# First x projection in the turn's banks, the second behind it; copies and sums on ScalarE, B turned inside z

## The edit

The first x (here B's) projection goes to the banks of `pw`, under the name `px_first`, and the second projection, into `px`, is issued directly behind C's instead of after the sums. ScalarE takes from VectorE the square inside softplus and the four copies from PSUM: dt, its transposed form, the sums and their transposed form; VectorE's maximum stands earlier. The first turn's C taps get a row of `y` as a buffer of their own instead of `u`. The transposes and sums that use `pw` come after the first taps have been read. In every turn B's transposes stand in the middle of the first z projection (ahead of the fifth of its eight steps) instead of before it. Left out below: a new semaphore, the number of softplus steps (12 instead of 13), the order of the copies' semaphore, and the buffer as an argument of the functions for taps, tanh and silu.

```diff
@@ -156,6 +156,7 @@
         po = pd[:, :, :].rearrange("p (r a) n -> p r (a n)", r=2)
+        px_first = pw[:, :, :].rearrange("p (b c) n -> p b (c n)", b=BATCH)
 
...
@@ -442,12 +444,12 @@
 
-            def project_z(m, n_z, n_c):
+            def project_z(m, n_z, n_c, before=None):
                 e.wait_ge(wz_hi_ok, done(m + 1))
                 e.wait_ge(wz_lo_ok, done(m + 1))
                 e.wait_ge(z_ok, done(n_z))
                 e.wait_ge(tapsc, done(3 * n_c))
-                project(pz, wz_hi, wz_lo, steps=STEPS[:-1])
+                project(pz, wz_hi, wz_lo, steps=STEPS[:-1], before=before)
 
@@ -464,22 +466,27 @@
                     before=split_wait).then_inc(pe_dt, 1)
-            project_x(0)
+            e.wait_ge(wx_hi_ok, done(1))
+            e.wait_ge(wx_lo_ok, done(1))
+            project(px_first, wx_hi, wx_lo).then_inc(pe_x, 1)
             project_z(0, 0, 0)
             project_z_end()
+            e.wait_ge(wx_hi_ok, done(2))
+            e.wait_ge(wx_lo_ok, done(2))
+            project(px, wx_hi, wx_lo).then_inc(pe_x, 1)
 
             e.wait_ge(s_par, 16 * 7)
             e.wait_ge(sp, done(NSP))
             for c in range(CH):
                 e.transpose(pd[:, c, :], y[:, 7, c * P:(c + 1) * P], ident).then_inc(pe_dtT, 1)
-            for c in range(CH):
-                e.transpose(pw[:, c, :], y[:, 6, c * P:(c + 1) * P], ident).then_inc(pe_dtT, 1)
-
             e.wait_ge(dt_cp, done(1))
             for c in range(CH):
                 mm = e.matmul(pd[:, c, :], xs[:, c, :], triu, start=True, stop=True)
             mm.then_inc(pe_cum, 1)
-            e.wait_ge(dt_cp, done(2))
+            e.wait_ge(taps, done(3))
+            for c in range(CH):
+                e.transpose(pw[:, c, :], y[:, 6, c * P:(c + 1) * P], ident).then_inc(pe_dtT, 1)
+            e.wait_ge(dt_cp, done(3))
             for c in range(CH):
@@ -540,8 +547,6 @@
 
-            project_x(1)
-
 
@@ -569,14 +574,17 @@
 
-                e.wait_ge(x_ok, done(m0 + 1))
-                e.wait_ge(ms_ok, done(g * CH))
-                e.wait_ge(e2_off, done(n0))
-                e.wait_ge(dt_cp, done(4))
-                for c in range(CH):
-                    mm = e.transpose(pw[:, c, :], xT[:, c * P:(c + 1) * P], ident)
-                mm.then_inc(pe_tb, 1)
-                project_z(m0 + 1, n0, g + 1)
+                def turn_b(b, k):
+                    if (b, k) == (1, 0):
+                        e.wait_ge(x_ok, done(m0 + 1))
+                        e.wait_ge(ms_ok, done(g * CH))
+                        e.wait_ge(e2_off, done(n0))
+                        e.wait_ge(dt_cp, done(4))
+                        for c in range(CH):
+                            mm = e.transpose(pw[:, c, :], xT[:, c * P:(c + 1) * P], ident)
+                        mm.then_inc(pe_tb, 1)
+
+                project_z(m0 + 1, n0, g + 1, turn_b)
                 project_z_end()
...
@@ -723,6 +731,18 @@
                 e.activation(wz_hi[:, :, :], wz_raw[:, :, :], ACT.Copy).then_inc(wz_hi_ok, 1)
+
+            def first_taps_alone():
+
+                e.wait_ge(par_ok, done(2))
+                e.wait_ge(pe_x, done(1))
+                e.activation(u[:, :].rearrange("p (b t) -> p b t", b=BATCH), px_first, ACT.Identity,
+                             bias=convx[:, 0:1, TAPS], scale=convx[:, 0:1, TAPS - 1]).then_inc(tap0, 1)
+                e.wait_ge(h_hi_ok, done(KH))
+                e.wait_ge(h_lo_ok, done(KH))
+                e.wait_ge(pe_z, done(1))
+                e.activation(y[:, 3, :].rearrange("p (b t) -> p b t", b=BATCH), pz[:, :, :], ACT.Identity,
+                             bias=convc[:, 0:1, TAPS], scale=convc[:, 0:1, TAPS - 1]).then_inc(tap0c, 1)
 
...
@@ -847,13 +867,22 @@
             split_x(1)
+            e.wait_ge(dt_exp, done(2))
+            e.wait_ge(sp, done(4))
+            e.activation(y[:, 5, :], y[:, 6, :], ACT.Square).then_inc(sp_sq, 1)
+            first_taps_alone()
             split_z(1)
-            e.wait_ge(par_ok, done(2))
-            first_tap(0, 0)
+            e.wait_ge(pe_dtT, done(CH))
+            e.activation(xs[:, :, :], pd[:, :, :], ACT.Copy).then_inc(dt_cp, 1)
+            e.wait_ge(pe_cum, done(1))
+            e.activation(y[:, 4, :].rearrange("p (c n) -> p c n", n=P), pd[:, :, :], ACT.Copy).then_inc(dt_cp, 1)
+            e.wait_ge(pe_dtT, done(2 * CH))
+            e.activation(dt_tok[:, :, :], pw[:, :, :], ACT.Copy).then_inc(dt_cp, 1)
             tanh_x(0)
-            first_tap_c(0)
-            tanh_c(0)
-            first_tap(1, 1)
+            tanh_c(0, y[:, 3, :])
+            e.wait_ge(pe_cum, done(2))
+            e.activation(a_tok[:, :, :], pw[:, :, :], ACT.Copy).then_inc(dt_cp, 1)
+            first_tap(1, 0)
             split_x(2)
...
@@ -967,14 +996,14 @@
         def _(e):
-            for s in (h_lo_ok, wdt_lo_ok, par_ok, sp, dt_cp, taps, tapsc, x_ok, c_ok, z_ok, btok_ok, g_ok, xs_ok, rec,
+            for s in (h_lo_ok, wdt_lo_ok, par_ok, sp, taps, tapsc, x_ok, c_ok, z_ok, btok_ok, g_ok, xs_ok, rec,
                       gl_ok, y_diag, e2_off, ylo_ok, ylo_early, m_blo, m_flo, ysum_ok, ms_ok, acc_ok, ln_st, ln_mv, ln_ve, ln_ok, m_xlo, m_m1, m_m3,
                       m_m2, m_si, m_g, m_glo, m_r):
                 e.sem_inc(s, 1)
 
-            def add_taps(ps, w, step, base, which):
-
-                u3 = u[:, :].rearrange("p (b t) -> p b t", b=BATCH)
+            def add_taps(into, ps, w, step, base, which):
+
+                u3 = into.rearrange("p (b t) -> p b t", b=BATCH)
                 for i in which:
...
@@ -1130,31 +1159,23 @@
             step(e.scalar_tensor_tensor(t5, v, -1.0, v, ALU.mult, ALU.min))
+            step(e.tensor_scalar(v, v, 0.0, None, ALU.max))
             e.wait_ge(dt_exp, done(2))
             step(e.scalar_tensor_tensor(t6, t7, 1.0, t6, ALU.add, ALU.mult))
-            step(e.tensor_tensor(t5, t6, t6, ALU.mult))
+            e.wait_ge(sp_sq, done(1))
             step(e.tensor_scalar(t7, t5, ATANH[4] / 16.0 ** 5, None, ALU.mult))
             for k in (4, 3, 2, 1):
                 step(e.scalar_tensor_tensor(t7, t7, ATANH[k - 1] / 16.0 ** k, t5, ALU.add, ALU.mult))
             step(e.scalar_tensor_tensor(t6, t7, 1.0, t6, ALU.add, ALU.mult))
-            step(e.tensor_scalar(v, v, 0.0, None, ALU.max))
             step(e.scalar_tensor_tensor(t6, t6, 0.5, v, ALU.mult, ALU.add))
             step(e.tensor_scalar(t7, t6, hv[:, 2:3], -1.0, ALU.mult, ALU.mult))
             assert n_sp == NSP
-            taps_x(0, (0,))
-            e.wait_ge(pe_dtT, done(CH))
-            e.tensor_copy(xs[:, :, :], pd[:, :, :]).then_inc(dt_cp, 1)
-            taps_x(0, (1,))
-            e.wait_ge(pe_dtT, done(2 * CH))
-            e.tensor_copy(dt_tok[:, :, :], pw[:, :, :]).then_inc(dt_cp, 1)
-            e.wait_ge(pe_cum, done(1))
-            e.tensor_copy(v, pd[:, :, :].rearrange("p c n -> p (c n)")).then_inc(dt_cp, 1)
-            taps_x(0, (2,))
-            e.wait_ge(pe_cum, done(2))
-            e.tensor_copy(a_tok[:, :, :], pw[:, :, :]).then_inc(dt_cp, 1)
+            e.wait_ge(tap0, done(1))
+            add_taps(u[:, :], px_first, lambda i: convx[:, 0:1, i], taps, 0, (0, 1, 2))
+            e.wait_ge(tap0c, done(1))
+            add_taps(y[:, 3, :], pz, lambda i: convc[:, 0:1, i], tapsc, 0, (0, 1, 2))
             silu_x(0, 0)
-            taps_c(0)
-            silu_c(0)
+            silu_c(0, y[:, 3, :])
             take_b(0)
...
```

More of the change, by code:

```diff
@@ L217, in build @@
         sp = sem("softplus_step")
+        sp_sq = sem("softplus_square_ready")
         dt_cp = sem("dt_copied")
@@ L305, in build @@
         ATANH = (0.3333333951321416, 0.19999355623542417, 0.14310103703406146, 0.10699280244049751, 0.12196954129740635)
-        NSP = 13
+        NSP = 12
         @block.sync
@@ L338, in _ @@
             e.wait_ge(wdt_hi_ok, done(1))
-            e.wait_ge(dt_cp, done(3))
+            e.wait_ge(dt_cp, done(2))
             e.dma_start(acum_scr, y[:, 4, :]).then_inc(s_scr, 16)
@@ L712, in _ @@
         def _(e):
-            for s in (h_hi_ok, wdt_hi_ok, wx_hi_ok, wz_hi_ok, wo_scaled, wo_hi_ok, dt_exp, a_exp, tap0, tap0c, th_x, th_c,
+            for s in (h_hi_ok, wdt_hi_ok, wx_hi_ok, wz_hi_ok, wo_scaled, wo_hi_ok, dt_exp, sp_sq, dt_cp, a_exp, tap0, tap0c, th_x, th_c,
                       th_z, l_relu, l_ok, dec_ok, wst_ok, e2_ok, yhi_ok, yhi_early, ysq_ok, m_xhi, m_bhi, m_fhi, m_hi1, m_hi3, m_hi2, m_th, m_ghi):
@@ L745, in tanh_x, with tanh_c @@
                 e.activation(thx[:, :], u[:, :], ACT.Tanh).then_inc(th_x, 1)
-            def tanh_c(g):
+            def tanh_c(g, src):
                 e.wait_ge(tapsc, done(3 * (g + 1)))
                 e.wait_ge(pe_off, done(g * TPG))
-                e.activation(CT[:, :], u[:, :], ACT.Tanh).then_inc(th_c, 1)
+                e.activation(CT[:, :], src, ACT.Tanh).then_inc(th_c, 1)
             def tanh_z(m, k, q):
@@ L899, in group @@
                     if not last and c == 2:
```

(12 more changed lines are left out.)

## What the kernel has to compute

```python
zxbcdt = hidden_states @ in_proj_w.T          # 512 -> z 8192, x 8192, B 1024, C 1024, dt 128
xBC = silu(conv1d(xBC, conv_w, taps=4) + conv_b)
dt = softplus(dt + dt_bias)
Adt = -exp(A_log) * dt                        # A_cumsum: its running sums in each chunk
L = exp(segment_sum(Adt));  G = C @ B.T       # 8 groups of 16 heads share B and C
y = (G * L) @ (x * dt) + carried_states + D * x
x = layernorm(x + rmsnorm_by_group(y * silu(z)) @ out_proj_w.T)
x = layernorm(x + ffn(x))
```

## Baseline

| | us |
| --- | --- |
| median of 3 runs | 1818.46 (1818.12 to 1819.92) |
| the profiled execution's own time | 1820.41 |
| its span | 1818.6 |
| TensorE (PE) busy | 1763.6 (97%) |
| VectorE (DVE) busy | 1392.7 (77%) |
| ScalarE (ACT) busy | 1127.5 (62%) |
| TensorE busy from 20 to 30 us, from 30 to 40 us, from 50 to 60 us | 5.30, 5.55, 9.94 |
| VectorE busy in the same stretches | 9.79, 9.02, 8.67 |

### Its profile

How to read it: one execution, slowest core, us unless ns; L and a number is a source line. 1 busy time by engine, 2 the same in 40 slices (tenths; PEclk the granted TensorE clock), 3 DMA queues, 4 the chain that set the end, 5 groups by cost and what they waited for, 6 DMA issues and landing times.

```text
span 1818.6 us, 32926 instructions
## 1 busy us (share of the span) xinstructions
PE 1763.6 (97%) x10359; PEld 1480.6 (81%) x10359; DVE 1392.7 (77%) x1503; ACT 1127.5 (62%) x2125; POOL 721.1 (40%) x696
## 2 busy tenths in 40 slices
PE   6999999999999999999999999999999999799998
PEld 5788788888888888878887888888887887678877
DVE  7788868886888778886888688877888688874444
ACT  3788638873788368854887388827885488332221
POOL 1356225541555136512662156414661356323310
PEclk8999999999999999999999999999999999899999
DMA  4233113220232022301331133202330233102201
GB/s 161 97 117 103 42 37 118 103 76 25 90 121 98 6 83 107 121 17 52 110 115 58 35 98 105 97 6 96 112 104 22 71 100 107 45 16 81 78 19 41
DMA packets 58054, 140.42 MB, mean 77 GB/s; under 512 B 7120, under 2 KB 18672, under 8 KB 49840
## 3 DMA queue, kind: packets, MB, share of 16 engines
q1 hardware_dynamic: 58032, 140.13, 23.1%
HBM read 137.49 MB, written 2.62 MB: 77 GB/s over the span
## 4 chain that ended last, share of the span: by engine, by line
PE 75%; issue 11%; DVE 8%; POOL 4%; ACT 1%; SPq 0%; DMA 0%; DVEq 0%; POOLq 0%; ACTq 0%
PE pz L433 7%; PE pz L435 7%; PE pz L434 7%; PE px L433 7%; PE px L435 7%; PE px L434 7%; PE pd L510 6%; PE pw L520 4%; PE pw L499 4%; PE pd L533 4%; PE pd L535 4%; PE pd L534 4%; PE pw L490 3%; DVE ysum L1093 2%; DVE u L982 1%
## 5 line engine op out<-in xcount | busy, mean ns | idle before, releaser
L765 ACT ACTIVATE L<-Ab,a_col 128x128 f32<-128x128 f32 x1024 | 306.9, 388 | 13.4 <-POOL a_col L1385 5.8
L982 DVE SCALAR_TENSOR_TENSOR u<-px,convx,u 128x1022 f32<-128x1022 f32 (+2 forms) x216 | 276.1, 1278 | 26.0 <-DVE u L982 10.0
L433 PE MATMUL pz<-hT_hi,wz_hi 128*128 128x512 f32 (+1 forms) x664 | 272.6, 410 | 0.9 <-DVE u L982 0.9
L433 PE MATMUL px<-hT_hi,wx_hi 128*128 128x512 f32 (+1 forms) x664 | 268.0, 404 | 0.4 <-DVE u L982 0.4
L435 PE MATMUL px<-hT_hi,wx_lo 128*128 128x512 f32 (+1 forms) x664 | 261.5, 394 | 0.0
L435 PE MATMUL pz<-hT_hi,wz_lo 128*128 128x512 f32 (+1 forms) x664 | 260.9, 393 | 0.0
L434 PE MATMUL pz<-hT_lo,wz_hi 128*128 128x512 f32 (+1 forms) x664 | 259.7, 391 | 0.0
L434 PE MATMUL px<-hT_lo,wx_hi 128*128 128x512 f32 (+1 forms) x664 | 259.5, 391 | 0.0
L1018 DVE TENSOR_TENSOR L<-L,G 128x1024 f32<-128x1024 f32 x128 | 168.5, 1355 | 89.8 <-ACT L L777 89.8
L533 PE MATMUL pd<-wo_hi,y_hi 128*128 128x512 f32 x512 | 205.0, 400 | 4.1 <-DVE y_lo L1081 4.1
L294 POOL TENSOR_TENSOR xsd<-xs,w_st 128x384 f32<-128x384 f32 x126 | 102.2, 832 | 252.8 <-DVE xs L1024 252.8
(11 more groups left out here) (166 smaller groups left out, 3649.5 us busy)
## 6 DMA issues: line engine op xcount, KB each, us to landing
Ab<-acum_scr SPq DMA_DIRECT2D x64, 1024.0 KB, 4.6
wx_raw<-in_wpair SPq DMA_DIRECT2D x73, 256.0 KB, 3.0
wz_raw<-in_wpair SPq DMA_DIRECT2D x73, 256.0 KB, 3.1
wo_raw<-in_wo SPq DMA_DIRECT2D x64, 256.0 KB, 2.6
wx_raw<-in_w1T SPq DMA_DIRECT2D x10, 256.0 KB, 2.9
wz_raw<-in_w3T SPq DMA_DIRECT2D x10, 256.0 KB, 2.9
wo_raw<-in_w2T SPq DMA_DIRECT2D x10, 256.0 KB, 2.9
y<-in_hT SPq DMA_DIRECT2D x4, 512.0 KB, 5.9
```

Source lines behind the costliest of these rows:

```text
L433: e.matmul(ps[0:rows, b, :], w_hi[:, k, 0:rows], hT_hi[:, k, t], start=(k == 0), stop=False)
L765: a = e.activation(L[:, h, c, :], Ab[:, h, c * P:(c + 1) * P], ACT.Relu, bias=a_col[:, c, h:h + 1], scale=-1.0)
L982: e.scalar_tensor_tensor(u3[:, :, back:LEN], ps[:, :, 0:LEN - back], w(TAPS - 1 - back), u3[:, :, back:LEN], ALU.mult, ALU.add).then_inc(s ...
```

## Measured

Run time stayed within half a per cent, down by 0.36%.

The changed kernel takes 1813.05 us (median of 10 runs, 1809.89 to 1815.03); the kernel before takes 1819.75 us over 10 runs (1818.12 to 1822.43). The ratio is 0.9964, with a 95% interval of 0.9954 to 0.9973: of 1819.75 us, that is 6.6 us (4.9 to 8.4) less. The profiled execution's span falls from 1818.6 to 1811.3 us.

The account below looks back on a forecast made before the run. TensorE, 97% busy over the span, waits 8.9 us in the first turn for VectorE's softplus chain. Starting the held-back projection 5.8 to 7.8 us earlier, taken as 6.7 and arriving almost whole, gives 1811.8 us, between 1808.5 and 1815.2.

Parts of the forecast that it names:

- The second projection (5.6 us) fits into the wait for softplus: First turn: the second x projection, 5.6 us, no longer waits for the first taps and fits TensorE's 8.9 us gap.
- Softplus ends 2.0 us earlier, near 32.1 us: First turn: square (2.21 us) becomes a ScalarE pass of about 1.1 us, maximum (0.69 us) moves into VectorE's wait.
- ScalarE's copies and the sums run beside VectorE's six taps: First turn, after softplus: VectorE has only six first taps, to about 39.9 us; four ScalarE copies and sums run beside.
- The forecast of 41 to 43 us for z: First turn: C's projection into z's banks, before at 49.70 us; spread is TensorE's short passes at full or half clock.
- B's copy and the second tile's taps end at 49.5 to 51.5 us: First turn, VectorE behind z: about 4.9 us of work holding back the projection that started at 57.32 us before.
- At the seven later turns nothing is won or lost: Later turns: B's transposes start without idle time before them, so moving them inside z changes order, not work; no gain.
- The way to no gain: Added ScalarE hops and half-clock z eat 4 us; seven turns lose 0.4 us each by transposes between matmuls: 1818.5 us.

## Looking back

### Why the prediction was right, and the step that missed

The forecast was 1811.8 us, 1808.5 to 1815.2; measured were 1813.05 us. The gain was forecast as 6.7 us and is 6.6 us (ratio 0.9964, 0.9954 to 0.9973). The times lie 1.3 us apart because the forecast started from the 1818.46 us of the first three runs, and all ten have a median of 1819.75 us.

The main cause: in the first turn the third projection into `px` starts at 50.66 instead of 57.32 us, 6.66 us earlier, since two chains were shortened together. TensorE's has 5.6 us less, the second projection, which now runs in what was an 8.9 us wait for softplus (1.5 us are left of it). VectorE's has no square, none of the four copies and no wait of C's taps for the x tile's buffer. Each of these parts taken back alone shows it: with the second projection back behind the sums the kernel took as long as before (ratio 1.0004, 0.9995 to 1.0014); with C's taps in the shared buffer again it took a little longer than before (1.0013, 1.0004 to 1.0023); with square, maximum and copies back on VectorE about a third of the gain was left (0.9987, 0.9977 to 0.9996). And with only the projections moved in the kernel before, and C's taps ahead of the last copy, nothing was won (1.0006, 0.9996 to 1.0015).

The steps, one by one:

- *The second projection (5.6 us) fits into the wait for softplus.* Right: TensorE was busy for all of 20 to 30 us, against 5.30 us before.
- *Softplus ends 2.0 us earlier, near 32.1 us.* It ended at 32.29 instead of 34.06 us, 1.8 us earlier, which is also what the forecast's own terms give: 2.21 and 0.69 us less 1.1. The square took 1.06 us on ScalarE. The Trainium skill's page "Perfetto Trace Analysis", section "Optimizing Scalar/DVE Operations", says that where VectorE is saturated it may pay to hand work that either can do to ScalarE. The trace agrees: VectorE was 9.02 us busy from 30 to 40 us before, and a copy of 128x1024 from PSUM took 1.02 us on ScalarE where it took 1.22 us on VectorE.
- *ScalarE's copies and the sums run beside VectorE's six taps.* This is the step that missed in part. The taps ended at 40.06 us, as forecast (39.9), but copies and sums did not run off the path: z started only at 41.91 us, as in TensorE's order it stands behind the sums, and the way there goes through transposes, a copy, sums (3.46 us at a granted clock of 0.57; 2.05 us at 1.00 with B's transposes ahead of z), two copies and the last sums. The forecast of 41 to 43 us for z had left room for the clock of these passes without laying out their chain, so its number held partly by that room.
- *B's copy and the second tile's taps end at 49.5 to 51.5 us.* Right: 50.62 us.
- *At the seven later turns nothing is won or lost.* Right in size: from the second turn's `G` to the eighth's the changed kernel took 1171.19 us and the one before 1170.79, 0.07 us a turn. With B's transposes ahead of z again in all turns the kernel was as fast (ratio 0.9954, 0.9937 to 0.9970), so no part of the gain could be measured for this one, in the first turn neither.
- *The way to no gain: a z projection at half clock and 0.4 us lost at each turn.* Neither came: z started with 0.48 us for its first matmul, and the turns lost 0.07 us each.

Not settled: by the profiles 6.2 us had arrived at the eighth turn and 7.3 us at the end of the span. From that turn's `G` to the end the traces take 395.4 us before, 394.3 with the change and 392.3 with the passes back on VectorE, though no edit acts there. In the last of these the granted clock was higher there than in the other two (0.83 for 0.79 from 1540 to 1580 us, 1.00 for 0.97 from 1580 to 1640 us); that this is the cause is not shown. So a microsecond between the spans of two single traces says little about the first turn.

### What to carry to other kernels

Where a fast engine waits for a slow one, filling its gap may be worth nothing until the slow engine's chain is shortened too, as here, and the other way round: name both chains up to the operation that needs both, and price each part of a change with the others left out. A buffer that two independent tiles share in turn is a link of the chain like any pass: here one row of spare memory, with no work saved and the rest of the change in place, decided over all of the 6.6 us. Work that "runs beside" should be laid out in its engine's own order before it is called off the path.

### What the runs showed of the hardware

- The same TensorE passes ran at either clock level from one kernel to the next. The 16 passes of the first sums took 2.05 us (granted clock 1.00) with C's taps in the shared buffer and with B's transposes ahead of z, 3.46 us (0.57) in the changed kernel, and 3.78 us (0.50) with the passes back on VectorE. In each, TensorE had waited 1.1 to 1.3 us right before them, behind transposes of about 1.07 us at a clock of 1.00. The wait ahead of those transposes doesn't tell the cases apart: 1.50 us with B's transposes ahead of z, where the sums then ran at full clock, and 1.52 us in the changed kernel. The windows view has a granted clock of 0.83 for the changed kernel from 30 to 40 us and 0.55 with the second projection late, where TensorE had waited 6.6 us ahead.
- VectorE's square took 2.21 us before, where GpSimd's subtraction (20.61 to 22.24 us) lay over it, and 1.23 us in the run with VectorE's passes back, where it began ahead of that subtraction (22.00 to 23.23 us, GpSimd from 22.25 us). The Trainium skill's page "SBUF — State Buffer", section "Who interferes with whom", says that a VectorE instruction with two inputs in SBUF contends with a GpSimd instruction that reads SBUF, and that the order of issue decides which of the two is held up. The traces agree: VectorE lost about 1 us where GpSimd was first, and where the square was first it was GpSimd's subtraction that grew, to 2.12 us from the 1.30 us that it took at 50.47 us of the same trace.
